# Macaron block on one core: routed tiles in plain float32, the shared expert with 512 moving tokens, pads filled first

**Trace summary.** One profiled execution on the slowest core, in us unless ns is written; L12 is line 12 of the kernel. 1 busy time (PEld: TensorE's weight loads), 2 busy tenths in 40 slices (PEclk: granted clock), 3 DMA queues, 4 the chain that ended last, 5 costly groups with the idle time before them and its releaser, 6 DMA issues.

```text
span 592.6 us, 11675 instructions
## 1 busy us (share of the span) xinstructions
PE 511.2 (86%) x3597; PEld 443.5 (75%) x3597; DVE 318.0 (54%) x1149; ACT 308.7 (52%) x803; POOL 246.0 (42%) x366
## 2 busy tenths in 40 slices
PE   8987199999919999999999999998888649999970
PEld 6576199999904689999999999973557549999960
DVE  4856044434437467777777777751774314344423
ACT  3675057777710554555455545544565316777750
POOL 3277314444410224455545554542037712354440
PEclk9899599999978999999999999999999959999995
DMA  9961430100059000000000000000001160000108
GB/s 198 238 222 51 121 92 31 32 26 30 24 142 166 11 1 2 2 2 2 2 1 2 1 2 1 2 1 2 2 22 55 50 187 25 25 31 29 32 15 212
DMA packets 41176, 31.00 MB, mean 52 GB/s; under 512 B 3838, under 2 KB 36741, under 8 KB 41120
## 3 DMA queue, kind: packets, MB, share of 16 engines
q1 hardware_dynamic: 31264, 19.17, 14.1%
q0 software_dynamic: 4544, 8.47, 4.4%
q10 hardware_dynamic: 5312, 2.62, 1.7%
HBM read 15.55 MB, written 15.61 MB: 53 GB/s over the span
## 4 chain that ended last, share of the span: by engine, by line
PE 62%; POOL 13%; DMA 8%; ACT 6%; issue 5%; DVE 5%; ACTq 0%; DVEq 0%; POOLq 0%; SPq 0%
PE bank L978 20%; PE bank L606 13%; POOL slots_dram L1089 10%; PE bank L596 6%; DMA slots_dram<-pad 3%; PE bank L587 3%; PE bank L589 3%; PE bank L588 3%; DMA stage<-y_dram 2%; PE bank L507 2%; PE bank L570 2%; PE bank L878 2%; ACT sq L923 2%; PE bank L899 1%; PE bank L880 1%
## 5 line engine op out<-in xcount | busy, mean ns | idle before, releaser
L1318 DVE TENSOR_TENSOR sq<-bank,relu 128x512 f32<-128x512 f32 x110 | 76.1, 692 | 108.7 <-ACT relu L681 108.4
L1095 POOL DMA_INDIRECT y_dram<-y_out,stage x78 | 75.6, 970 | 122.2 <-ACT y_out L695 118.8
L606 PE MATMUL bank<-proj_w,hid_t 128*128 (+1 forms) x880 | 117.7, 278 | 0.0
L606 PEld LDWEIGHTS bank<-proj_w,hid_t 128*128 128x128 f32 x880 | 108.6, 195 | 0.0
L681 ACT ACTIVATE relu<-bank 128x512 f32<-128x512 f32 x110 | 65.7, 597 | 56.5 <-PE bank L589 54.4
L1089 POOL DMA_INDIRECT slots_dram<-rows,slots x64 | 63.4, 991 | 70.2 <-DVE slots L460 31.8
L596 PE MATMUL bank<-ident,sq 128*128 128x128 f32 x440 | 67.0, 276 | 1.6 <-DVE sq L1318 1.5
L596 PEld LDWEIGHTS bank<-ident,sq 128*128 128x128 f32 x440 | 55.2, 141 | 17.6 <-DVE sq L1318 2.9
L687 ACT COPY hid_t<-bank 128x512 f32<-128x512 f32 x110 | 64.0, 582 | 2.2 <-PE bank L596 1.8
L973 POOL TENSOR_TENSOR sq<-sq,last_rows 128x128 f32<-128x128 f32 x48 | 21.9, 456 | 85.6 <-DVE sq L954 85.6
L507 PE MATMUL bank<-ones 128*128 128x512 f32 x68 | 38.0, 704 | 15.3 <-DVE res L1347 12.7
(11 more groups left out here) (245 smaller groups left out, 1317.1 us busy)
## 6 DMA issues: line engine op xcount, KB each, us to landing
slots_dram<-pad SPq DMA_DIRECT2D x2, 2535.0 KB, 17.5
stage<-slots_dram SPq DMA_DIRECT2D x18, 260.0 KB, 5.4
stage<-experts SPq DMA_DIRECT2D x1, 2048.0 KB, 16.3
proj_w<-experts SPq DMA_DIRECT2D x1, 2048.0 KB, 21.9
stage<-y_dram SPq DMA_DIRECT2D x8, 256.0 KB, 5.5
stage<-y_dram ACTq DMA_DIRECT2D x8, 256.0 KB, 6.1
y_dram<-y_out,stage POOLq DMA_INDIRECT x78, 2.2
res<-x SPq DMA_DIRECT2D x4, 256.0 KB, 3.9
```

What stands on the lines that cost most here:

```text
L606: last = nc.tensor.matmul(bank[4 + i % 2][:, 0:P], hid_t[:, i % 2, f_cols], proj_w[:, k, f_cols], start=j == 0, stop=j == FJ - 1)
L1095: nc.gpsimd.indirect_dma_start(y_dram.ap(), bass.IndirectOffsetOnAxis(tiles[:, t, P:P + 1].bitcast(U32), 0), y_out[:, t % YBUFS, :], None, ...
L1318: nc.vector.tensor_tensor(sq[:, i % 2, :], bank[i % 2][:], relu[:, i % 2, :], ALU.mult)\
```

**Starting point.**

| | before |
|---|---|
| median of 3 runs | 594.35 us (591.94 to 594.61) |
| profiled execution | 594.47 us, span 592.6 us |
| TensorE busy over the span | 511.2 us (86%) |
| 78 to 164 us (routed tiles): PE busy, ACT, DVE, POOL, granted clock | 85.92, 61.95, 35.19, 36.14 us, 1.00 |
| 489 to 574 us (the same, second feed-forward) | 84.92, 61.61, 33.75, 35.93 us, 1.00 |
| transposes of the first routed tiles start; first fc of a routed tile starts | 71.21 us; 78.33 us |
| ReLU of a tile (L681, ScalarE); square (L1318, VectorE); result scatter (L1095, GpSimd) | 597 ns; 692 ns; 970 ns |
| chain that ended last, largest | PE L978 20%, PE L606 13%, POOL L1089 10%, PE L596 6% |

**Task.**

```python
def _mlp(x, w_fc, w_proj):                       # d_ff = 512
    return jnp.square(jax.nn.relu(x @ w_fc.T)) @ w_proj.T

def _L0_ffn_ref(x, router_w, w_fc, w_proj, shared_fc, shared_proj):
    ...                                          # softmax router, the best 2 of E = 8 experts
    for e in range(E):
        out = out + _mlp(flat, w_fc[e], w_proj[e]) * combine[:, e:e + 1]
    out = out + _mlp(flat, shared_fc, shared_proj)

x = x + 0.5 * _L0_ffn_ref(_layernorm(x), ...)
x = x + _L0_attn_ref(_layernorm(x), W_Q, W_KV, W1, b1, W2, b2)
x = x + 0.5 * _L0_ffn_ref(_layernorm(x), ...)
```

**Patch.** Routed tiles: fc takes the weights as stationary side and the transposed tokens (128 columns) as moving side, four plain float32 products, so that the hidden layer comes out transposed and the squares are the stationary side of the projection as they are. VectorE copies each tile's fc weights to a fixed place, `tile_w`, two tiles ahead; it reads the experts' numbers for that. Shared expert: fc stays in parts, now with the weights stationary and 512 tokens moving; its projection is one float32 product per 128 hidden columns, and its result is copied, transposed back and added per group of four blocks. Its last two steps wait for the end of the scatter. The parts of the experts' fc weights are gone. SyncE issues the fill of the pads ahead of the shared fc weights' load.

```diff
@@ pe_tiles @@
+            def shared_fc(i):
+                g, f_cols = i // FJ, slice(i % FJ * P, (i % FJ + 1) * P)
...
+                wide, cols = bank[i % 2][:], slice(g * COLS, (g + 1) * COLS)
+                w_hi, w_lo = (shared_parts[:, n, f_cols] for n in range(2))
+                nc.tensor.matmul(wide, w_hi, lnT_hi[:, cols], start=True, stop=False)
+                nc.tensor.matmul(wide, w_hi, lnT_lo[:, cols], start=False, stop=False)
+                nc.tensor.matmul(wide, w_lo, lnT_hi[:, cols], start=False, stop=True).then_inc(fc_done, 1)
+            def shared_project(i):
...
+                nc.tensor.matmul(bank[4 + g % 2][:], proj_w[:, 0, j * P:(j + 1) * P], sq[:, i % 2, :],
+                                 start=j == 0, stop=j == FJ - 1).then_inc(proj_done, 1)
+            def shared_rows(g):
...
+                for b in range(GRP):
+                    last = nc.tensor.transpose(bank[2 + g % 2][:, b * P:(b + 1) * P], y_out[:, b, :], ident[:])
-                nc.tensor.matmul(wide, x_hi, fc_parts[:, 0, k, :], start=True, stop=False)
-                nc.tensor.matmul(wide, x_hi, fc_parts[:, 1, k, :], start=False, stop=False)
-                nc.tensor.matmul(wide, x_lo, fc_parts[:, 0, k, :], start=False, stop=True).then_inc(fc_done, 1)
-            def squares_transposed(i):
...
+            def fc(i):
+                pe.wait_ge(tileT_copied, f * NQ + tile_q(i) + 1)
+                pe.wait_ge(tile_w_copied, r0 + i - NS + 1)
...
+                    last = nc.tensor.matmul(bank[i % 2][:, f_cols], tile_w[:, i % 2, f_cols],
+                                            tileT[:, tile_q(i) % 2, tile_cols(i)], start=True, stop=True)
...
-                    last = nc.tensor.matmul(bank[4 + i % 2][:, 0:P], hid_t[:, i % 2, f_cols], proj_w[:, k, f_cols],
+                    last = nc.tensor.matmul(bank[4 + i % 2][:, 0:P], sq[:, i % 2, f_cols], proj_w[:, k, f_cols],
                                             start=j == 0, stop=j == FJ - 1)
...
+            for i in range(NTILES + 1):
                 if i == NS // 2:
+                    experts = tile_experts(pe, f)
+                if i == NS - 2:
+                    pe.wait_ge(scattered, 16 * TOPK * NBLK * (f + 1))
+                if i < NS:
+                    shared_fc(i)
+                if 1 <= i <= NS:
+                    shared_project(i - 1)
+                if NS <= i < NTILES:
+                    fc(i)
+                if i > NS:
+                    project(i - 1, experts[i - 1 - NS])
...
+                if i == NS - 1:
+                    transposed(0)
@@ act_tiles @@
-            def hidden(i):
...
-                elif f == 0 and i < NG + E:
-                    k = i - NG + 1
-                    act.wait_ge(w_in[2], 16)
-                    act_weights_high(act, k)
@@ SyncE @@
-            sp.dma_start(stage[:, 0:F], experts[:, 0, 0, :]).then_inc(w_in[0], 16)
             sp.wait_ge(consts_made, 2)
             fill(0)
+            sp.dma_start(fc_w[:, 0, :], experts[:, 0, 0, :]).then_inc(w_in[0], 16)
             sp.dma_start(proj_w[:, 0, :], experts[:, 0, 1, :]).then_inc(w_in[1], 16)
...
@@ ScalarE @@
             act.wait_ge(w_in[0], 16)
-            act_weights_high(act, 0)
+            act_weights_high()
             act_ffn(act, 0)
@@ VectorE, tiles_of @@
+                def weights_copied(t):
...
+                    nc.vector.tensor_copy(tile_w[:, t % 2, :].rearrange("p (a c) -> p a c", a=1),
+                                          fc_w[:, experts[t], :]).then_inc(tile_w_copied, 1)
+                for i in range(NTILES):
+                    squared(i)
+                    if i == NS // 2:
+                        experts = tile_experts(dve, f)
+                    if NS - 2 <= i < NTILES - 2:
+                        weights_copied(i + 2 - NS)
...
```

More of the change, by code:

```diff
@@ L41 @@
 FIRST_AHEAD = 4
+STAGE = max(NT * ROW + TOPK * T, 4 * T + 2 * COLS)
 KEY_PARTS = 5
@@ L147, in mk_macaron @@
         ln_t = sb("ln_t", [P, T])
-        fc_parts = sb("fc_parts", [P, 2, E + 1, F], F32R)
+        fc_w = sb("fc_w", [P, E + 1, F])
+        shared_parts = sb("shared_parts", [P, 2, F], F32R)
+        tile_w = sb("tile_w", [P, 2, F])
         proj_w = sb("proj_w", [P, E + 1, F])
-        stage = sb("stage", [P, (E + 1) * 2 * FJ * P])
+        stage = sb("stage", [P, STAGE])
         router_sb = sb("router_sb", [P, E])
@@ L207, in mk_macaron @@
         kk_r = rounded[:, 1, :].rearrange("p (b d) -> p b d", d=P)
-        work = sb("work", [P, 2, 2, COLS], F32R)
-        tileT_hi, tileT_lo = work[:, 0], work[:, 1]
+        tileT = sb("tileT", [P, 2, COLS])
         relu = sb("relu", [P, 2, F])
         sq = sb("sq", [P, 2, F])
-        hid_t = sb("hid_t", [P, 2, F])
         y_out = sb("y_out", [P, YBUFS, P])
@@ L274, in mk_macaron @@
         tileT_done = sem("tileT_done")
-        tileT_hi_done = sem("tileT_hi_done")
-        tileT_lo_done = sem("tileT_lo_done")
+        tileT_copied = sem("tileT_copied")
+        tile_w_copied = sem("tile_w_copied")
         fc_done = sem("fc_done")
@@ L279, in mk_macaron @@
         sq_done = sem("sq_done")
-        sqT_done = sem("sqT_done")
-        hidT_done = sem("hidT_done")
         proj_done = sem("proj_done")
         y_made = sem("y_made")
+        yT_copied = sem("yT_copied")
+        yrows_done = sem("yrows_done")
+        shared_added = sem("shared_added")
         y_stored = [sem(f"y_stored{n}") for n in range(YBUFS)]
@@ L551, in pe_columns, with tile_experts @@
             pe_keep_busy(5)
+        def tile_experts(eng, f):
+            eng.wait_ge(words_done, f + 1)
+            packed = [eng.value_load(words[0:1, n:n + 1], min_val=0, max_val=(1 << 24) - 1) for n in range(NWORDS)]
+            return [bass.ds(((packed[t // PER_WORD] >> (3 * (t % PER_WORD))) & 7) + 1, 1) for t in range(NT)]
         def tile_q(i):
@@ L561, in pe_tiles @@
         def pe_tiles(pe, f):
-            n0 = f * NTILES
+            n0, r0, g0 = f * NTILES, f * NT, f * NG
+            def shared_fc(i):
+                g, f_cols = i // FJ, slice(i % FJ * P, (i % FJ + 1) * P)
+                pe.wait_ge(lnT_lo_done, g0 + g + 1)
+                if f == 0 and i == 0:
+                    pe.wait_ge(w_lo_done, 1)
+                    pe.wait_ge(w_in[1], 16)
+                if n0 + i >= 2:
+                    pe.wait_ge(sq_done, n0 + i - 1)
+                wide, cols = bank[i % 2][:], slice(g * COLS, (g + 1) * COLS)
[4 more added lines that the diff above has]
+            def shared_project(i):
+                g, j = i // FJ, i % FJ
+                pe.wait_ge(sq_done, n0 + i + 1)
+                if j == 0 and g0 + g >= 2:
+                    pe.wait_ge(yT_copied, g0 + g - 1)
+                nc.tensor.matmul(bank[4 + g % 2][:], proj_w[:, 0, j * P:(j + 1) * P], sq[:, i % 2, :],
+                                 start=j == 0, stop=j == FJ - 1).then_inc(proj_done, 1)
+            def shared_rows(g):
+                pe.wait_ge(yT_copied, g0 + g + 1)
+                if g0 + g >= 2:
+                    pe.wait_ge(shared_added, g0 + g - 1)
+                for b in range(GRP):
+                    last = nc.tensor.transpose(bank[2 + g % 2][:, b * P:(b + 1) * P], y_out[:, b, :], ident[:])
+                last.then_inc(yrows_done, 1)
             def transposed(q):
@@ L567, in transposed @@
                 if n >= 2:
-                    pe.wait_ge(tileT_lo_done, n - 1)
+                    pe.wait_ge(tileT_copied, n - 1)
                 for t in range(q * GRP, min((q + 1) * GRP, NT)):
@@ L591, in squares_transposed @@
-            def squares_transposed(i):
[L592 to L603, removed]
+            def fc(i):
+                pe.wait_ge(tileT_copied, f * NQ + tile_q(i) + 1)
+                pe.wait_ge(tile_w_copied, r0 + i - NS + 1)
+                if f == 0 and i == NS:
+                    pe.wait_ge(proj_in, 16)
+                pe.wait_ge(sq_done, n0 + i - 1)
@@ L604, in project @@
                 for j in range(FJ):
                     f_cols = slice(j * P, (j + 1) * P)
-                    last = nc.tensor.matmul(bank[4 + i % 2][:, 0:P], hid_t[:, i % 2, f_cols], proj_w[:, k, f_cols],
+                    last = nc.tensor.matmul(bank[i % 2][:, f_cols], tile_w[:, i % 2, f_cols],
+                                            tileT[:, tile_q(i) % 2, tile_cols(i)], start=True, stop=True)
+                last.then_inc(fc_done, 1)
+            def project(i, k):
+                t = i - NS
+                pe.wait_ge(sq_done, n0 + i + 1)
+                if t < 2:
+                    pe.wait_ge(yT_copied, g0 + NG - 1 + t)
+                else:
+                    pe.wait_ge(y_made, r0 + t - 1)
+                for j in range(FJ):
+                    f_cols = slice(j * P, (j + 1) * P)
+                    last = nc.tensor.matmul(bank[4 + i % 2][:, 0:P], sq[:, i % 2, f_cols], proj_w[:, k, f_cols],
@@ L607, in project @@
                                             start=j == 0, stop=j == FJ - 1)
```

(73 more changed lines are left out.)

**Effect.** Run time went down by 1.6%.

| | before | after |
|---|---|---|
| median | 593.62 us (8 runs, 591.55 to 594.61) | 583.71 us (8 runs, 582.76 to 585.67) |
| ratio, 95% interval | | 0.9844 (0.9824 to 0.9865) |
| span of the profiled execution | 592.6 us | 581.1 us |
| last row scatter issued, first feed-forward | 65.85 us | 75.15 us |
| from it to the first result scatter: first, second feed-forward | 19.91, 19.39 us | 14.34, 14.02 us |

The kernel is 1.56% faster, where 27 us were forecast. By the ratio that is 9.3 us of 593.62; the two medians are 9.9 apart, and the two profiled spans 11.5. The rows of the table say where it comes from: 5.6 and 5.4 us are won between the last row scatter and the first result, 4.4 us in each run of 39 tiles, and 9.3 us are lost ahead of the last row scatter of the first feed-forward.

What follows compares the result with a forecast made beforehand. TensorE in the routed tiles was taken as the bound of the changed part. 594.35 less 38 saved plus 9 lost gave 565, stated as 567 us for a tile somewhat over 1.65, range 557 to 580.

Steps and rivals of the forecast that it cites:

- A tile becomes 1.65, a saving of 0.37, or 14 us over 38 tiles: Routed tiles: dropping transposes (0.43) and pricing four float32 fc products at 0.82 instead of 0.77 cuts a tile from 2.02 us.
- The 1.65 of other products between covers that narrowly: Routed tiles: ReLU (0.60), squaring (0.69) and hand-overs take about 1.5 us after fc, hidden behind TensorE's other products.
- the strongest way to the other side: Routed tiles: late square or VectorE-holding copy keeps tiles at 2.1 us, total about 599 us; slower was given 0.03.
- I put 5 us on this: Routed part's start, each feed-forward: shared tiles done while tiles load, one pipeline stage gone; 5 us saved.
- The scatter starts about 9 us later: First feed-forward only: shared fc weights load behind the fill, delaying ScalarE's normalisation and the slots; about 9 us lost.
- 38 against 9: Whole kernel: 19 us saved per feed-forward, 38 in all, against 9 us lost to the reordered fill.

**Why the prediction was right in direction and wrong in size.**

The kernel got 9.3 us faster. In the trace 11.0 us were won at the start of the two routed parts and 8.8 in their tiles, and 9.3 were lost ahead of the end of the first row scatter, where a load stood behind a large fill. The forecast was 27 us faster, and what it had wrong are the tiles, from which it took 28. TensorE sets the pace of these 39 tiles in both feed-forwards. Per tile the transposes of the squares (0.44 us) and three wide products (0.69, what is left of the tile's 2.02 after 0.44 and the projection's 0.89) gave way to four plain float32 products, which cost 0.89 us and not the forecast's 0.82, and a wait of 0.19 us for the square came in at every second tile. So a tile takes 1.87 us and not 1.65.

The other parts of the balance came out as forecast. The start of the routed part gave 5.6 and 5.4 us, with the last products of the shared expert run while the tiles load, and one stage less. The order of two loads took 9.3 us back: with the 256 KB load of the shared weights put ahead of the fill of the pads again, the kernel took 572.45 us, 10.3 less. That the transposes cost TensorE's time is shown by putting them alone back: the kernel took 610.7 us in one run, 28 more than the changed kernel, 24.8 of them in the tiles. (Where kernels are compared by time, here and below, the difference is taken from their ratios to the kernel before, which ran beside each.)

Point by point:

- "A tile becomes 1.65, a saving of 0.37, or 14 us over 38 tiles" is the step that failed; the tiles gave 4.4 us. Two things were wrong. First, the price of four float32 products was taken as 0.82 us, from the start of the projection's products to the start of the next fc product. The starts of the loads in the kernel before give the true one (transposes, projection, next fc):

```profile
87.40 0.59 PEld L596 LDWEIGHTS bank<-ident,sq 128*128 128x128 f32 x4
87.96 0.97 PEld L606 LDWEIGHTS bank<-proj_w,hid_t 128*128 128x128 f32 x8
88.85 0.19 PEld L587 LDWEIGHTS bank<-fc_parts,work 128*128 128x128 f32 x1
```

  From 87.96 to 88.85 are 0.89 us. The 0.07 lies in the change of kind: the recorded start of the first fp32r product comes sooner behind its load (0.03, 88.85 to 88.88) than that of a float32 product (0.10, 87.96 to 88.06). Counted twice it makes a tile 1.78 us instead of 1.65, and 38 tiles 5 us longer than forecast. The second is the wait that the next point tells of.
- "The 1.65 of other products between covers that narrowly" (about 1.5 us of ReLU and square) failed too. Beside the records of ReLU and square (0.60 and 0.69) it left 0.2 us for all hand-overs, and they are 0.68: 0.31 from the end of fc to the ReLU (which starts 1.20 us after fc's first load, not 0.89), 0.03 to the square, and 0.34 from the end of the square to the load that waits for it. Start to start the way takes 1.20 + 0.60 + 0.03 + 0.69 + 0.34 = 2.86 us against 2.67 us of products, and TensorE waits 0.19 us at every second tile. With the square made in two halves the way is shorter, first to last result goes from 74.8 to 71.6 us, and the kernel took 575.8 us, 7.4 less. The forecast named this as the strongest way to the other side, a square too late for its projection or a copy that holds VectorE, with tiles at 2.1 us and 599 us in all. The square was late, but by 0.19 at every second tile, which makes 1.87; the copy took 0.42 us and held nothing up, since the square started 0.03 us behind the ReLU with VectorE idle before it. Of the 9.6 us missing in a feed-forward (14 less 4.4) the price of the products and this wait are about 8; about 1 more is the end: before, the last three results came 1.63 and 1.28 us apart, faster than the 2.02 that the sum took.
- "I put 5 us on this" for the start of the routed part was right: 5.6 and 5.4 us. With the last shared products put back between the transposes of the first routed tiles and their fc, the stretch was 3.4 us longer in each feed-forward and the kernel 6.1 us slower. TensorE idles ahead of this stretch (11.67 us in the changed kernel, 14.45 with the old order), and its first products run at granted clock 0.50. With the new order the granted clock is 0.76 from 80 to 84 us and 1.00 from 84 to 88; with the old one it is 0.50 and 0.83 there, with the first routed fc still to come. The removed stage of transposes and copies goes with the other 2.2.
- "The scatter starts about 9 us later" was right, down to the mechanism: the load landed behind the fill, ScalarE waited 12.51 us for it, and the last row scatter moved by 9.3 us. Against the changed kernel with the load first the order costs more, 10.3 us by the times and 11.3 at the last row scatter, which came at 63.85 there and at 65.85 in the kernel before. The Trainium skill, in DMA: Bandwidth & Descriptors, section "Two DMAs through the same engine are not ordered", says that descriptors of one queue of one DMA engine start in order, and that when a later one is complete an earlier one has surely finished reading but not surely writing. The traces agree with the order of the starts: 256 KB landed 19.5 us after issue behind the 2.5 MB of the fill and 4.6 us after issue ahead of it.
- The sum was 38 against 9; the trace gives 4.4 + 4.4 + 5.6 + 5.4 = 19.8 against 9.3, that is 10.5 of the 11.5 us between the spans. The two terms of the tiles, forecast 28 and measured 8.8, hold the whole error. The tile was 0.22 us over the forecast (1.78 and half of 0.19, against 1.65), over two times 38 tiles 17 us; from the sum of 565 to the upper end of the range, 580, there was room for 0.20 and for nothing else. With the load ahead of the fill and the square in halves together the kernel took 566.8 us; that this is the forecast's 567 is chance, since the forecast counted the loss of the load order in.

**What to carry to other kernels.**

The cost of a group of products is the distance between the starts of its loads and the next group's, in a steady stretch; between two kinds of products the starts of the products themselves are shifted. When a stage is taken out of a pipeline, the way from a product through the other engines back to TensorE must be compared start to start with the products that are left in between, and cutting the last elementwise step in two is a cheap remedy (7.4 us here). A load that an engine needs early must not be issued in one queue behind a large one that is needed late (10.3 us here), and work that must run at the low clock is best put where TensorE would wait for a transfer anyway (6.1 us here).

**What the runs showed of the hardware.**

- A plain float32 product with 128 moving columns took 0.22 us (four in 0.89), as much as an fp32r product with 512 columns, 0.23 (three in 0.69, by difference: 2.02 less 0.44 less 0.89; in the kernel before the loads of the second and third and of the transposes behind them start at 86.94, 87.17 and 87.40, also 0.23 apart), both at granted clock 1.00: nearly four times the cost per column. The Trainium skill, in FP8 and Floating Point Precision, section "TensorE Precision Notes", has true float32 as four passes through the array; the trace agrees for products.
- Four float32 transposes of 128 columns took 0.44 us (with the transposes put back, load starts 107.30 to 107.74), half as much as four products of the same shape.
- VectorE's copy of 128 x 512 float32 with the source chosen by a register took 0.42 us, and GpSimd's result scatters beside it 0.97 us each, as before. With the square in halves most of them took 1.02 or 1.03; why is open.
- A square of 256 columns from PSUM took 0.42 us where 512 took 0.69, and two in a row started 0.33 apart, so that the two halves end 0.75 us after the first starts, 0.06 later than the whole one.
